# Two output chunks in one PSUM bank, added to the residual by one VectorE operation

**Trace summary.** One profiled execution on the slowest core, in us unless ns is written; L12 is line 12 of the kernel. 1 busy time (PEld: TensorE's weight loads), 2 busy tenths in 40 slices (PEclk: granted clock), 3 DMA queues, 4 the chain that ended last, 5 costly groups with the idle time before them and its releaser, 6 DMA issues.

```text
span 2226.7 us, 90088 instructions
## 1 busy us (share of the span) xinstructions
PE 2180.9 (98%) x35930; PEld 1949.3 (88%) x35930; DVE 1456.7 (65%) x3685; ACT 1069.6 (48%) x2707; POOL 60.5 (3%) x128
## 2 busy tenths in 40 slices
PE   6999999999999989999999999999999999999998
PEld 3677776777776769999999999999999999999998
DVE  6888888888888855655555555555555555555555
ACT  5777777777777743323332332233233323332332
POOL 3000000000000000000000000000000000000000
PEclk9999999999999999999999999999999999999999
DMA  7788788887788792314133133113323314331303
GB/s 251 254 314 292 278 315 285 297 297 279 275 296 287 261 376 95 116 40 154 40 116 130 64 116 116 59 59 116 116 73 125 112 44 150 116 116 59 116 22 115
DMA packets 162923, 375.24 MB, mean 169 GB/s; under 512 B 63073, under 2 KB 80609, under 8 KB 132705
## 3 DMA queue, kind: packets, MB, share of 16 engines
q1 hardware_dynamic: 152544, 298.73, 37.7%
q0 software_dynamic: 10112, 72.36, 8.7%
HBM read 228.95 MB, written 142.08 MB: 167 GB/s over the span
## 4 chain that ended last, share of the span: by engine, by line
PE 89%; DMA 4%; SPq 2%; DVE 2%; issue 2%; ACT 1%; DVEq 0%; ACTq 0%
PE bank L1513 21%; PE bank L1403 17%; PE bank L1515 11%; PE bank L1558 9%; PE bank L1559 9%; PE bank L1560 9%; DMA stage<-w_in 3%; PE bank L1360 3%; PE bank L1362 3%; PE bank L1361 3%; PE bank L1528 1%; PE bank L1573 1%; PE bank L1574 1%; PE bank L1530 1%; DVE over L1139 0%
## 5 line engine op out<-in xcount | busy, mean ns | idle before, releaser
L1513 PE MATMUL bank<-xs,w 128*128 128x128 f16 x8192 | 625.4, 219 | 3.2 <-DVE xs L1037 1.9
L1403 PE MATMUL bank<-w,xs 128*128 128x512 f16 (+1 forms) x3072 | 555.9, 328 | 2.7 <-DVE w L1045 2.7
L1513 PEld LDWEIGHTS bank<-xs,w 128*128 128x128 f16 x8192 | 475.9, 98 | 3.8 <-issue 3.7
L1403 PEld LDWEIGHTS bank<-w,xs 128*128 128x128 f16 x3072 | 289.8, 98 | 164.9 <-issue 6.9
L1515 PE MATMUL bank<-xs,w 128*128 128x64 f16 x8192 | 406.3, 193 | 0.5 <-issue 0.4
L1558 PE MATMUL bank<-y,wf 128*128 128x128 f16 x2048 | 349.6, 220 | 2.0 <-ACT us L902 2.0
L1559 PE MATMUL bank<-y,wf 128*128 128x128 f16 x2048 | 349.5, 219 | 0.0
L1560 PE MATMUL bank<-y,wf 128*128 128x128 f16 x2048 | 349.5, 219 | 0.0
L875 ACT ACTIVATE over<-bank 128x256 f32<-128x256 f32 x256 | 96.0, 375 | 525.5 <-PE bank L1515 525.5
L1515 PEld LDWEIGHTS bank<-xs,w 128*128 128x128 f16 x8192 | 336.1, 98 | 0.8 <-issue 0.7
L877 ACT CAST y<-over 128x256 f16<-128x256 f32 x256 | 103.7, 405 | 282.9 <-DVE over L1218 282.9
(11 more groups left out here) (185 smaller groups left out, 4003.6 us busy)
## 6 DMA issues: line engine op xcount, KB each, us to landing
w<-ws POOLq DMA_DIRECT2D x68, 1024.0 KB, 7.0
stage<-w_in SPq DMA_DIRECT2D x64, 1024.0 KB, 8.1
ws<-wf SPq DMA_DIRECT2D x64, 1024.0 KB, 6.0
xr<-x_in SPq DMA_DIRECT2D x31, 1024.0 KB, 9.3
x<-xr SPq DMA_DIRECT2D x31, 1024.0 KB, 4.4
xr<-x SPq DMA_DIRECT2D x124, 256.0 KB, 3.8
out<-xr SPq DMA_DIRECT2D x124, 256.0 KB, 2.3
wk<-y SPq DMA_DIRECT2D x16, 448.0 KB, 5.5
```

The costliest lines, as they stand in the source:

```text
L1403: e = mm(zps[q % 2][h][:, 0:hi - lo], lhs, rhs[:, k, lo:hi], start=(k == 0 and lhs is a and rhs is wq_h), stop=(k == K - 1 and lhs is b))
L1513: mm(both, hi[:, k, c], x_k, start=(k == 0), stop=False)
```

**Old kernel.**

- median of 3 runs: 2225.84 us (2224.99 to 2226.59)
- the profiled execution's own time: 2228.29 us
- its span: 2226.7 us
- TensorE (PE) busy: 2180.9 us, 98%
- VectorE (DVE) busy: 1456.7 us, 65%
- ScalarE (ACT) busy: 1069.6 us, 48%
- matmuls of the output product and the other three-part products (L1360 to L1362), share of the chain that ended last: 3% for each of three lines

**Computes.**

```python
def _L0_attn_ref(x, Wqkv, bqkv, Wo, bo):
    ...
    qkv = jnp.einsum('bsc,cf->bsf', x, Wqkv) + bqkv
    ...
    attn = jnp.einsum('bqd,bkd->bqk', q, k) * scale
    attn = jax.nn.softmax(attn, axis=-1)
    out = jnp.einsum('bqk,bkd->bqd', attn, v)
    return jnp.einsum('bqd,dc->bqc', out, Wo) + bo
...
x = x + _L0_attn_ref(_L0_cond_ref(x, L0_cond_weights, itok_B_0_15), L0_attn_Wqkv, L0_attn_bqkv, L0_attn_Wo, L0_attn_bo)
x = x + _L0_ffn_ref(_L0_cond2_ref(x, itok_B_0_15, L0_cond2_weight), L0_ffn_W, L0_ffn_b, L0_ffn_A, L0_ffn_B, L0_ffn_gate_w, L0_ffn_gate_b)
```

**Change tried.** Chunks m and m + 1 (m even) now go to the two halves of one bank of 512 columns, laid out as batch, chunk, token; the bank is `wops[(m // 2) % 2]`. VectorE does nothing for an even chunk and after the odd one adds both with one operation over 512 columns. The semaphore `s_res` counts pairs, so TensorE's wait before chunk m and the waits for the last addition of a group or of the stage are rewritten in pairs.

```diff
--- before.py
+++ after.py
@@ -84,7 +84,7 @@
     HALF, NLOAD = NB // 2, NC + 1
     UNITS_A = NC * TS
     assert UNITS_A == NP and IA == 16
-    FA = 8 * GA
+    FA, RA = 8 * GA, 4 * GA
 
     ctx = ExitStack()
     with ctx:
@@ -398,7 +398,7 @@
 
             def store_x1(i, u):
 
-                wait(sp, s_res, i, 16, 8 * (u + 1))
+                wait(sp, s_res, i, 8, 4 * (u + 1))
                 sp.sem_inc(s_turn_sp, 1)
                 sp.dma_start(x1[bass.ds(4 * (2 * i + u), 4), :, :].rearrange("b p n -> p b n"),
                              group_cols(2 * i + u).rearrange("p (b n) -> p b n", b=4)).then_inc(s_st[u], 16)
@@ -510,7 +510,7 @@
             body(IA - 1, last=True)
             last_g = group_cols(GA - 1).rearrange("p (b n) -> p b n", b=4)
             for h in range(2):
-                sp.wait_ge(s_res, FA - 4 + 4 * h)
+                sp.wait_ge(s_res, RA - 2 + 2 * h)
                 n = slice(h * BT // 2, (h + 1) * BT // 2)
                 sp.dma_start(x1[NB - 4:NB, :, n].rearrange("b p n -> p b n"), last_g[:, :, n]).then_inc(s_last, 16)
 
@@ -1063,11 +1063,13 @@
 
 
                 for m in ms:
+                    if m % 2 == 0:
+                        continue
                     wait(dve, s_ft, i, 16, 8 * u + m + 1)
                     wait(dve, s_f, i, 16, 8 * u + m + 1)
-                    ring = chunk_view(2 * i + u, m)
-                    v.scalar_tensor_tensor(out=ring, in0=wops[m % 2][:, 0:2 * P].rearrange("p (b s) -> p b s", b=4),
-                                           scalar=1.0 / (SO * SW), in1=ring, op0=ALU.mult,
+                    ring = group_cols(2 * i + u).rearrange("p (b n) -> p b n", b=4)[:, :, (m - 1) * S:(m + 1) * S]
+                    two = wops[(m // 2) % 2][:, :].rearrange("p (b n) -> p b n", b=4)
+                    v.scalar_tensor_tensor(out=ring, in0=two, scalar=1.0 / (SO * SW), in1=ring, op0=ALU.mult,
                                            op1=ALU.add).then_inc(s_res, 1)
 
             def sums(i, u):
@@ -1413,10 +1415,12 @@
                     pe.wait_ge(s_wl, K + 4)
                     pe.wait_ge(s_sort, S_SEGMENTS + 1)
                 for m in ms:
-                    wait(pe, s_res, i, 16, 8 * u + m - 1)
+                    wait(pe, s_res, i, 8, 4 * u + m // 2 - 1)
                     c = slice(m * P, (m + 1) * P)
-                    three(wops[m % 2][:, 0:2 * P],
-                          [(wo_h[:, d, c], wo_l[:, d, c], oh[:, u, d, :], ol[:, u, d, :]) for d in range(2)]
+                    to = wops[(m // 2) % 2][:, :].rearrange("p (b m s) -> p b m s", b=4, m=2)[:, :, m % 2, :]
+                    three(to,
+                          [(wo_h[:, d, c], wo_l[:, d, c], *(o[:, u, d, :].rearrange("p (b s) -> p b s", b=4)
+                                                            for o in (oh, ol))) for d in range(2)]
                           ).then_inc(s_f, 1)
 
             def a_step(i, q, last=False):
@@ -1626,7 +1630,7 @@
                     b_step(i, q, first)
 
             pe.wait_ge(s_order, 1)
-            pe.wait_ge(s_res, FA)
+            pe.wait_ge(s_res, RA)
             pe.sem_inc(s_c2, 1)
             for i in range(IB):
                 b_body(i, first=(i == 0))
```

**Outcome.** Change in run time: +0.22%.

The changed kernel takes 2230.72 us (median of 17 runs, 2228.48 to 2233.62), against 2225.43 us (2223.01 to 2227.19) of the kernel before in the same rounds: ratio 1.0022, 95% interval 1.0015 to 1.0029. It is slower by 3.3 to 6.5 us, 5.3 us in the medians. Its profiled execution took 2228.84 us, with a span of 2227.2 us.

A forecast was written before the change was run, and what follows sets the result against it. The prediction took TensorE to bound the first stage, its matmuls unchanged; +3.9 - 1.2 + 0.3 = +3.0 us gave 2228.8 us, a slight loss within 0.2%, range 2225.2 to 2231.5 us.

The forecast's parts named there:

- VectorE's saved time is off the path: First stage, VectorE: one addition for two saves 0.13 us per pair, 128 pairs, some 17 us that TensorE never waited for.
- A later store, load, conversion and restart of TensorE: Loop steps of the first stage: a group's last addition lasts 0.28 us longer, delaying these in about 14 steps, +3.9 us.
- The last step gives 1.2 us back: Last loop step: TensorE's third chunk goes to a free bank without waiting for the first addition, -1.2 of 1.3 us.
- The final addition takes 0.3 us: End of the first stage: the very last addition stands in front of the next stage and adds 0.28 us.
- The strongest way to the other side: Load of weight unit 1: busy DMA queues, not issue, set its landing; the 3.9 us fall away, time about 2224.9 us.

**Why the prediction was right in its mechanism, and a little short in size.**

**The main cause.** The changed kernel is slower by 5.3 us in the medians (2230.72 against 2225.43 us, ratio 1.0022, interval 1.0015 to 1.0029) because the last addition of the first group in each loop step ends 0.27 us later. It was one operation of 0.41 us on 256 columns, and is one of 0.68 us on 512, started at the same point. SyncE's store of the group waits for it, and the load of the next piece of the second stage's weights stands behind that store in SyncE's fixed order. The load comes late by as much, ScalarE converts it late, the split of q and k follows, and TensorE, which has no other slack, stalls 0.72 us a loop step where it stalled 0.45 us (7.9 against 5.0 us in eleven steps). Two runs show this from both sides. With the pairs taken back in the first group only, half of all, the stall was 5.4 us and the time that of the kernel before (ratio 0.9997, 0.9988 to 1.0006). With no pair at all, but one addition of the first group moved next to the last, so that the last ends 0.34 us later, the stall was 8.5 us and the kernel as slow as the changed one (ratio 1.0020, 1.0011 to 1.0029).

**VectorE's saved time is off the path: right, but mis-sized.** I had put it at 17 us, from two durations of 0.41 us against one of 0.69 us. It was 7.9 us. Operations in a row overlap: the operation behind an addition of 256 columns starts 0.33 us after it (418.63 and 418.96 us in the kernel before), behind one of 512 columns 0.60 us (420.44 and 421.04 us), which makes 0.06 us saved a pair and 7.7 us for 128 pairs. The Trainium skill ("Vector Engine (DVE) Microarchitecture Reference", "Measured stream behaviour on trn2") gives about 1.04 ns a column plus about 75 ns an instruction once the queue overlaps; these rows agree (0.34 and 0.61 us by that rule). The term decided nothing, since nobody waited for it.

**A later store, load, conversion and restart of TensorE, 0.28 us each in 14 loop steps, +3.9 us: right.** The stall grew by 0.27 us a step, and TensorE left the last of these stalls 4.03 us later. The Trainium skill ("DMA: Bandwidth & Descriptors", "Anatomy of one DMA — SWDGE (gpsimd) path", whose remark is about the DMA engines in general) says that a wait on a semaphore is made by the issuing sequencer before it dispatches, and not by the DMA engines; the trace agrees for SyncE in that the store was issued about 0.4 us after the addition's end, in both kernels, with all later issues behind it.

**The last step gives 1.2 us back, because TensorE no longer waits for the first addition: the size met in the trace by luck, the reason wrong.** The wait of 1.28 us is gone, but 1.18 us of waiting for the split of q and k and 0.54 us more at the next wait took its place. What the changed kernel gained there, 1.17 us in all, comes from the half clock at which the kernel before ran behind its wait (granted 0.50 for 3.1 us), 1.65 us, and the prediction had no such term. Two kernels without pairs, with a weight load moved in SyncE's order, had the same wait and kept a granted clock of 1.00 behind it; they took 9.11 us for the stretch for which the changed kernel took 9.09 us and the kernel before 10.26 us. So at one and the same clock the removed wait gave nothing in these executions.

**The final addition takes 0.3 us: about right.** From the last wait that is alike in both kernels (1.36 us, ended at 802.55 us before and 805.22 us after) to the start of the second stage, 0.19 us were added.

**The sum.** +3.0 us was forecast; the second stage begins 2.9 us later in the trace; the medians differ by 5.3 us, with an interval of 3.3 to 6.5 us. The measured loss is just over the 0.2% to which I had given a chance of 0.27. The two traces are one execution each and can't show the missing 0.4 to 3.6 us. One term that may hold part of it is the credit of 1.2 us: without it the same sum is 3.9 + 0.3 = 4.2 us, inside the interval. The runs point that way but don't prove it. Where the granted clock of the whole run was the same, 0.997, six runs of the changed kernel took 2230.2 us on average, and the kernel before, in later rounds, 2225.9 us (13 runs) and 2225.6 us (9 runs), 4.3 and 4.6 us less. But in all three traces that have the wait of 1.28 us and SyncE's loads in their original order the half clock was there, so how often it falls away stays open.

**The strongest way to the other side, a landing set by busy queues and not by the issue: wrong for this load, but not without weight.** With the same load issued 2.9 us earlier behind the group's store, the stall fell from 7.9 to 4.0 us in the changed kernel and from 5.0 to 0.7 us in the one before; the load itself took 9.7 instead of 8.2 us, so that about half of the lead was lost in the queues. When the load was moved so far ahead that it ran beside another one, the stall stayed, 9.1 and 7.1 us, with ScalarE waiting for other loads.

**What I had wrong while testing.** I took the dependence on the last addition for one of a single load, and expected the change to cost nothing once that load was out early. It still cost 4.9 us (2229.31 against 2224.38 us), 3.3 us of it in the stall. The load of the following piece comes 17.5 us after the addition's end in both kernels: whatever is late at the head of that row of issues is late at its end.

**What to carry to other kernels.**

Merging two operations into one saves the engine that runs them a little, but puts off the first of two results and the end of the last one; look up who is released by that end, before adding up the savings. An engine with a third of its time free can still hold a release that decides, when a DMA queue issues in a fixed order behind it and the bound engine has no slack. Where such a queue issues with little rest, moving one transfer forward in it can hand the delay to the next one. And a wait that a change removes is a gain only after the waits behind it have been looked at: here 1.28 us went and 1.72 us came.

**What the runs showed that I had not expected.**

- The same code of the second stage took between 1412.6 and 1415.0 us in eight executions, a scatter larger than the difference between the two profiled spans (0.5 us). 1.6 us of it is a stretch at half clock behind a wait of 1.96 us that all eight have: it came in three of them and not in the other five. A span of one execution says little about an effect of 0.2%; a stall that repeats says more.
- At the end of the loop TensorE stood for a time that no semaphore explains, between 1.25 and 5.18 us in six of the eight kernels, longest in the two of these six where it had got there earliest. What it waited for these runs don't show.
